# Edge plan by pairs of chunks, turns of three far and two near pairs, earlier plan rows and a split load of plan numbers

### What is the reference?

```python
def _L3_gnn_ref(x, edge_index, W1, b1, W2, b2, Wl, bl):
    row, col = (edge_index[0], edge_index[1])       # src, dst
    n, d = x.shape
    xc = x[row]
    xn = x[col]
    h = jax.nn.relu(xc @ W1[:d] + xn @ W1[d:] + b1)
    mask = jax.nn.sigmoid(h @ W2 + b2)[:, 0]
    seg_sum = jax.ops.segment_sum(mask, row, num_segments=n)
    w = mask / (seg_sum[row] + 1e-09)
    agg = jax.ops.segment_sum(w[:, None] * xn, row, num_segments=n)
    deg = jax.ops.segment_sum(jnp.ones_like(mask), row, num_segments=n)
    out_emb = jnp.where((deg > 0)[:, None], 0.5 * x + 0.5 * agg, x)
    return jax.nn.relu(out_emb @ Wl + bl)
edge_index = jnp.stack([src, dst])
...
x = _layernorm(x + _L0_gnn_ref(...)); x = _layernorm(x + _L1_gnn_ref(...)); x = _layernorm(x + _L2_gnn_ref(...))
x = _layernorm(x + _L3_gnn_ref(x, edge_index, ...))
```

### What was edited?

The plan is made from pairs of chunks instead of groups of four. A turn holds three far pairs, in two parts of four and two chunks, and two near pairs: ten chunks instead of twelve, six gathers instead of eight. Near pairs fill up to 409/1024 of all pairs (before: a third of the groups). A one-hot row load covers two chunks, so SyncE issues seven of them per turn instead of four, each of half the size, and three row-column loads instead of two. SyncE fetches the plan row for two turns on at the start of a turn instead of at its end. TensorE reads 3 plan numbers ahead of the first far part and 6 behind it, instead of 16 at once. VectorE clears the accumulator and makes `lo16` only after the row indices are staged. `plan_edges` forms its rows by 13 rounds of one-hots over 1664 slots, accumulated as short wide results on two or three partitions, and stores them with eight DMAs. The chunk keys (`keys`) are kept in SBUF for it.

```diff
-GROUPS = SC // 4
-TURNS = 104
-STEP_W = 36
+PAIRS = SC // 2
+TURNS = 280
+STEP_W = 32
...
 def plan_edges(nc, m):
...
+            for j in range(NJ):
+                if j >= 4:
+                    dve.wait_ge(s_summed, j - 3)
+                nc.vector.tensor_scalar(far_hot[:, j % 4, :], axis[:, 0:FS], slots[:, j, 1:2], None, ALU.is_equal)
+                nc.vector.tensor_scalar(near_hot[:, j % 4, :], axis[:, :], slots[:, j, 0:1], None, ALU.is_equal).then_inc(s_hot, 1)
+            dve.wait_ge(s_summed, NJ)
+            nc.vector.tensor_scalar(far_v[:, :].rearrange("r (a s) -> r a s", a=2), psf[0:2, :, 0:FH], none_at[0:2, 0:1], None, ALU.add)
+            for c, (c0, c1) in enumerate(CUTS):
+                nc.vector.tensor_scalar(near_e[:, c0 // 2:c1 // 2], psn[0:3, c, 0:c1 - c0:2], none_at[0:3, 0:1], None, ALU.add)
+                ins = nc.vector.tensor_scalar(near_v[:, c0:c1], psn[0:3, c, 0:c1 - c0], none_at[0:3, 0:1], None, ALU.add)
...
+            for j in range(NJ):
+                for a in (0, 1):
+                    ins = nc.tensor.matmul(psv[:, j, a:a + 1], slot[0:1, a, j * P:(j + 1) * P], one, start=True, stop=True)
...
+            for j in range(NJ):
+                pe.wait_ge(s_hot, j + 1)
+                for b in (0, 1):
+                    nc.tensor.matmul(psf[0:2, b, 0:FH], of_far[:, j, :], far_hot[:, j % 4, b * FH:(b + 1) * FH], start=j == 0, stop=j == NJ - 1)
+                for c, (c0, c1) in enumerate(CUTS):
+                    ins = nc.tensor.matmul(psn[0:3, c, 0:c1 - c0], of_near[:, j, :], near_hot[:, j % 4, c0:c1], start=j == 0, stop=j == NJ - 1)
...
 def edge_attention(nc, m):
+    FAR, NEARBY, KINDS = (0, 1), 2, (0, 1, 2)
+    SIZE, CHUNK, PAIR = (4, 2, 4), (0, 4, 6), (0, 2, 3)
+    CHUNKS, TWOS, FARS = 10, 5, 6
...
+                for q in range(TWOS):
+                    sp.dma_start(lo[:, h, q, :], rows_at(m.low_rows, base[q])).then_inc(s_low[h], 16)
+                for b, q in enumerate(twos(NEARBY)):
+                    sp.dma_start(rel[:, h, b, :], rows_at(m.near_rows, base[q])).then_inc(s_low[h], 16)
...
             def step(t, h, i, seen):
 
+                sp.wait_ge(s_read, t + 1)
+                sp.sem_inc(s_seen_sp, 1)
+                if seen >= 1:
+                    sp.wait_ge(s_read_pe, t)
+                sp.sem_inc(s_seen_sp, 1)
+                fetch_steps(t + 2, h)
                 sp.wait_ge(s_steps[1 - h], i * 16 + (16 + 16 * h))
...
                 then = fetch_rows(1 - h, 1 - h)
                 fetch_next(then, h, i)
-                sp.wait_ge(s_read, t + 1)
-                sp.sem_inc(s_seen_sp, 1)
-                if seen >= 1:
-                    sp.wait_ge(s_read_pe, t)
-                sp.sem_inc(s_seen_sp, 1)
-                fetch_steps(t + 2, h)
...
-                v = load(pe, 1 - h, 0, 16)
-                pe.sem_inc(s_read_pe, 1)
+                far, near = load(pe, 1 - h, 0, PAIR[NEARBY]), None
                 for g in KINDS:
-                    lookups(t, g, v[4 * g:4 * g + 4], v[12:16], seen)
+                    if g in FAR:
+                        lookups(t, g, far[PAIR[g]:PAIR[g] + SIZE[g] // 2], None, seen)
+                    else:
+                        lookups(t, g, near[0:SIZE[g] // 2], near[SIZE[g] // 2:], seen)
+                    if g == FAR[0]:
+                        near = load(pe, 1 - h, PAIR[NEARBY], TWOS + G - PAIR[NEARBY])
+                        pe.sem_inc(s_read_pe, 1)
                     if seen >= 1:
                         sums(t, g, 1 - h, seen)
...
-            nc.vector.memset(m.acc[:, :, :], 0.0)
-            dve.sem_inc(s_add, 16)
-            nc.vector.memset(near_x[:, :, :], 1.0)
-            nc.vector.memset(got[:, :, :, :, ROW:ROW + 4], 1.0).then_inc(s_ones, 1)
-            nc.vector.tensor_copy(lo16[:, :], m.slot_src[:, 0:SCP])
...
-            stage_rows(base[0:2], 0)
-            stage_rows(base[4:6], 1)
+            stage_rows(base, 0)
+            stage_rows(base[TWOS:], 1)
+            nc.vector.memset(near_x[:, :, :], 1.0)
+            nc.vector.memset(got[:, :, :, ROW:ROW + 4], 1.0).then_inc(s_ones, 1)
+            ch(nc.vector.tensor_copy(lo16[:, :], m.slot_src[:, 0:SCP]))
...
+            nc.vector.memset(m.acc[:, :, :], 0.0)
+            dve.sem_inc(s_add, 16)
             turns(dve, step, after=after)
```

More of the change, by code:

```diff
@@ L32 @@
 LEAST = 3
-GROUPS = SC // 4
-assert GROUPS * 21845 < 1 << 24
-TURNS = 104
-PLAN_ROWS = 212
-STEP_W = 36
+PAIRS = SC // 2
+TURNS = 280
+assert 3 * (TURNS - 2) >= PAIRS and (PAIRS + 5) * 10923 < 1 << 24
+PLAN_ROWS = 284
+STEP_W = 32
 ACT_FROM = 5
@@ L764, in plan_edges @@
 def plan_edges(nc, m):
-    BLK = [(b, min(P, GROUPS - b)) for b in range(0, GROUPS, P)]
-    NB4 = len(BLK)
+    NJ = SCP // P
+    FS, NS = 3 * TURNS, 4 * TURNS
+    FH = FS // 2
+    CUTS = [(c, min(c + 512, NS)) for c in range(0, NS, 512)]
     with ExitStack() as ctx:
@@ L772, in plan_edges @@
         sem = lambda n: nc.alloc_semaphore("pl_" + n)
[L773 to L788, removed]
@@ L789, in plan_edges @@
-        psn = ctx.enter_context(nc.psum_tensor("pl_near_ps", [P, 512], F32))
-        s_line, s_const, s_none, s_v, s_slots, s_values, s_hots, s_rows, s_plan, s_put = (
-            sem(n) for n in ("line", "const", "none", "v", "slots", "values", "hots", "rows", "plan", "put"))
+        line = sb("line", [1, SCP])
+        ordinal = sb("ordinal", [1, PAIRS])
+        narrow, upto, near, taken = (sb(n, [1, PAIRS]) for n in ("narrow", "upto", "near", "taken"))
+        to_near, to_far = sb("near_slot", [1, PAIRS]), sb("far_slot", [1, PAIRS])
@@ new lines, in plan_edges @@
+        slot = sb("slot", [1, 2, SCP])
+        filled, count_i = sb("filled", [1, 1]), sb("count_int", [1, 1], I32)
+        room, far_n, trips = sb("room", [1, 1]), sb("far_pairs", [1, 1]), sb("trips", [1, 1], I32)
+        column = sb("column", [P, NJ])
+        none_at = sb("none_at", [P, 1])
+        axis = sb("axis", [P, NS], F16)
+        slots = sb("slots", [P, NJ, 2])
+        of_far, of_near = sb("of_far", [P, NJ, 2], F16), sb("of_near", [P, NJ, 3], F16)
+        far_hot, near_hot = sb("far_hot", [P, 4, FS], F16), sb("near_hot", [P, 4, NS], F16)
@@ new lines, in plan_edges @@
+        far_v, near_v, near_e = sb("far_values", [2, FS], I32), sb("near_values", [3, NS], I32), sb("near_evens", [3, NS // 2], I32)
+        none = sb("none", [P, 4 * STEP_W], I32)
+        psv = ctx.enter_context(nc.psum_tensor("pl_values_ps", [P, NJ, 2], F32))
+        psf = ctx.enter_context(nc.psum_tensor("pl_far_ps", [P, 2, 512], F32))
+        psn = ctx.enter_context(nc.psum_tensor("pl_near_ps", [P, 3, 512], F32))
+        s_line, s_const, s_none, s_v, s_slots, s_values, s_hot, s_summed, s_plan, s_put = (
+            sem(n) for n in ("line", "const", "none", "v", "slots", "values", "hot", "summed", "plan", "put"))
@@ L795, in _ @@
         def _(sp):
-            sp.dma_start(line[:, :, :], m.chunk_lines[2 * CJ:5 * CJ, :].rearrange("(a j) p -> (a j p)", a=3).rearrange("(o a c) -> o a c", o=1, a=3)).then_inc(s_line, 16)
+            sp.dma_start(line[:, :], m.chunk_lines[4 * CJ:5 * CJ, :].rearrange("(o j) p -> o (j p)", o=1)).then_inc(s_line, 16)
             sp.wait_ge(s_none, 1)
-            sp.dma_start(m.plan.rearrange("(p r) w -> p (r w)", r=2), none[0:PLAN_ROWS // 2, :]).then_inc(s_put, 16)
+            sp.dma_start(m.plan.rearrange("(p r) w -> p (r w)", r=4), none[0:PLAN_ROWS // 4, :]).then_inc(s_put, 16)
             sp.wait_ge(s_put, 16)
             sp.wait_ge(s_plan, 1)
[L801 to L807, removed]
+            to = lambda first, c0, n, turns=TURNS: m.plan[first:first + turns, c0:c0 + n].rearrange("(o t) w -> o t w", o=1)
+            far = lambda r: far_v[r:r + 1, :].rearrange("o (t a) -> o t a", a=3)
+            close = lambda r: near_e[r:r + 1, :].rearrange("o (t k) -> o t k", k=2)
+            sp.dma_start(to(1, 0, 3), far(1)).then_inc(s_put, 16)
+            sp.dma_start(to(2, 16, 3), far(1)).then_inc(s_put, 16)
+            sp.dma_start(to(0, 21, 3), far(0)).then_inc(s_put, 16)
+            sp.dma_start(to(0, 26, 3, TURNS - 1), far(0)[:, 1:, :]).then_inc(s_put, 16)
+            sp.dma_start(to(1, 3, 2), close(1)).then_inc(s_put, 16)
+            sp.dma_start(to(2, 19, 2), close(1)).then_inc(s_put, 16)
+            sp.dma_start(to(1, 5, 4), near_v[2:3, :].rearrange("o (t k) -> o t k", k=4)).then_inc(s_put, 16)
+            sp.dma_start(to(0, 24, 2), close(0)).then_inc(s_put, 16)
+            sp.wait_ge(s_put, 144)
         @block.gpsimd
@@ L854, in _ @@
[L854 to L861, removed]
@@ L862, in _ @@
-            nc.vector.tensor_copy(plan[:, :, 8:16], close[:, :, 0:8])
-            nc.vector.tensor_scalar(plan[:, :, 16:18], far[:, :, :, 4], float(GROUPS), 4.0, ALU.add, ALU.mult)
-            nc.vector.tensor_scalar(plan[:, :, 18], close[:, :, 8], float(GROUPS), 4.0, ALU.add, ALU.mult).then_inc(s_plan, 1)
+            ch(nc.vector.tensor_scalar(slot[:, 1, 0:SC:2], to_far[:, :], -1.0, None, ALU.add))
```

(94 more changed lines are left out.)

134 lines of the change are left out of this document (62 added, 72 removed).

### What does the profiler show before the change?

How to read it: one execution, slowest core, us unless ns; L and a number is a source line. 1 busy time by engine, 2 the same in 40 slices (tenths; PEclk the granted TensorE clock), 3 DMA queues, 4 the chain that set the end, 5 groups by cost and what they waited for, 6 DMA issues and landing times. The chain is left out here.

```text
span 4226.5 us, 94148 instructions
## 1 busy us (share of the span) xinstructions
PE 3509.0 (83%) x20637; PEld 2395.8 (57%) x20638; DVE 2990.6 (71%) x11952; ACT 2187.8 (52%) x6957; POOL 1537.1 (36%) x1256
## 2 busy tenths in 40 slices
PE   5878882698888999995997898688888888888884
PEld 2377781333333444443445345588888888888883
DVE  8899987699888888885003001688878888887785
ACT  2178894266677787884002001455555555555554
POOL 0078884000000000001002001377777777777770
PEclk8955555799999999997999999899999999999996
DMA  2011113001111222221983885355555555555551
GB/s 49 1 11 16 15 16 83 10 35 44 62 72 80 86 98 94 99 88 65 328 304 131 304 304 197 121 151 151 151 150 150 152 154 151 151 151 150 150 149 41
DMA packets 276478, 498.31 MB, mean 118 GB/s; under 512 B 92441, under 2 KB 192944, under 8 KB 276256
## 3 DMA queue, kind: packets, MB, share of 16 engines
q1 hardware_dynamic: 209922, 347.11, 24.5%
q0 software_dynamic: 66336, 149.10, 13.0%
HBM read 391.18 MB, written 104.89 MB: 117 GB/s over the span
## 5 line engine op out<-in xcount | busy, mean ns | idle before, releaser
L1706 POOL DMA_INDIRECT xs<-edge_table,ea_row_stage x1088 | 1084.4, 997 | 347.7 <-issue 328.5
L1257 PE MATMUL a_agg_ps<-a_adj_ring,parts 128*128 128x512 f16 (+1 forms) x2548 | 523.9, 369 | 46.5 <-DMA a_adj_ring<-adjacency 46.5
L1926 ACT ACTIVATE slot_dst<-ea_onehot,ea_mask 128x128 f32<-128x128 f16 x1632 | 535.7, 399 | 13.2
L1056 PE MATMUL ab_agg_ps<-ab_adj_stage,parts 128*128 128x512 f16 x1911 | 531.4, 388 | 0.0
L1880 PE MATMUL ea_psz<-parts,ea_onehot_t 128*128 x2176 | 310.2, 287 | 200.6 <-issue 182.5
L1920 ACT ACTIVATE ea_mask<-ea_dot,b 128x4 f32<-128x4 f32 x408 | 121.3, 297 | 669.5 <-DVE slot_src L1831 657.8
L1397 POOL TENSOR_TENSOR parts<-xs,parts 128x896 f16<-128x896 f32 x7 | 13.2, 1881 | 1227.8 <-ACT parts L1391 1227.8
L441 POOL DMA_INDIRECT records<-both_parts,record_row x98 | 350.2, 3574 | 291.9 <-ACT both_parts L467 267.1
L1129 ACT ACTIVATE ab_src_off<-iota,ab_neg_src 128x128 f16<-128x128 f16 x712 | 282.2, 396 | 307.7 <-issue 141.2
L1891 PE MATMUL ea_psa<-xs,slot_dst 128*128 128x129 f32 x3264 | 438.6, 278 | 1.8 <-ACT slot_dst L1926 1.8
L1257 PEld LDWEIGHTS a_agg_ps<-a_adj_ring,parts 128*128 128x128 f16 x2548 | 242.2, 98 | 328.3 <-DMA a_adj_ring<-adjacency 47.3
(11 more groups left out here) (391 smaller groups left out, 6448.5 us busy)
## 6 DMA issues: line engine op xcount, KB each, us to landing
a_adj_ring<-adjacency SPq DMA_DIRECT2D x182, 896.0 KB, 4.6
ea_low_rows<-low_rows SPq DMA_DIRECT2D x411, 128.0 KB
adjacency<-ab_adj_stage SPq DMA_DIRECT2D x91, 512.0 KB, 2.6
adjacency<-ab_adj_stage SPq DMA_DIRECT2D x91, 384.0 KB, 2.3
ea_near_rows<-near_rows SPq DMA_DIRECT2D x137, 128.0 KB
xs<-edge_table,ea_row_stage POOLq DMA_INDIRECT x1088
edge_table<-vx SPq DMA_DIRECT2D x12, 512.0 KB, 2.9
ea_row_stage<-row_columns SPq DMA_DIRECT2D x272, 2.0 KB
```

The lines of the kernel that those rows point to most:

```text
L1056: ins = nc.tensor.matmul(agg_ps[:, :], lhs(r, t), stage[:, k, :], start=start and r == 0, stop=stop and r == parts - 1)
L1257: ins = nc.tensor.matmul(ps[:, h, 0:width], lhs(r, t), ring[:, g % SLOTS, k * DB:k * DB + width], start=t == 0 and r == 0, stop=t == NT - ...
L1706: nc.gpsimd.indirect_dma_start(got[:, h, g, k, 0:ROW], None, m.table, bass.IndirectOffsetOnAxis(ap=row_s[:, h, g, k:k + 1], axis=0)).then_ ...
L1926: ins = nc.scalar.activation(hot_m[:, g, k, :], hot[:, h, g, :, k], ACT.Copy, scale=mask[:, g, k:k + 1])
```

### What were the times without the change?

| | before |
|---|---|
| time, median of 3 runs | 4230.69 us (4224.89 to 4231.37) |
| profiled execution, its own time | 4228.22 us |
| span of the profiled execution | 4226.5 us |
| TensorE busy | 3509.0 us (83%) |
| VectorE busy | 2990.6 us (71%) |
| ScalarE busy | 2187.8 us (52%) |
| GpSimd busy | 1537.1 us (36%) |

### Faster or slower?

The edit hardly moved the run time (+0.25%).

The changed kernel takes 4238.32 us (median of 13 runs, 4229.95 to 4249.56) against 4229.63 us (14 runs). The ratio is 1.0025, with a 95% interval of 1.0016 to 1.0034: slower by a quarter of a per cent.

A forecast was written before the change was run, and what follows sets the result against it. The near chunks' loop, 8.5 to 9.0 us a turn, was taken to bound the edge stage. 4230.7 less 2 (turns) and 6 (start) plus 28 (plan stage), with a little for row-load waits, was given as 4248 us, range 4190 to 4300.

The forecast's parts named there:

- What set the turn before: Edge stage, old kernel: GpSimd sets the 10.4 us turn, each of eight gathers taking 0.997 us plus 0.3 us of issue.
- The main cause: Edge stage: six gathers would save GpSimd 155 us, but the near chunks' loop holds 162 turns at 8.75 us, 1418 against 1420.
- That the near loop hangs on no far chunk: Edge stage: the near chunks' loop, 4.4 us of lookups plus 4.47 us to the next, about 8.8 us, needs no far chunk.
- The step on the earlier plan row: Edge stage: earlier plan row and split load mostly remove TensorE idle time that the near loop or GpSimd would cover anyway.
- The start of the edge stage: Before the first gather: clearing the accumulator and the casts no longer stand ahead of it, saving about 6 us.
- The plan stage: Plan stage: longer one-partition lines, 26 transposing matmuls, 13 rounds of wide one-hots, seven evictions and eight stores cost 28 us more.
- The other side: Edge stage: near loop closes in 8.4 us with two chunks in the second far part, 4195 us; chance of faster 0.32.
- the waits on seven row loads: Edge stage: waits on seven row loads a turn instead of four, given only "a little" in the sum.

### Why was the prediction right in the time, and which of its steps were wrong?

**What set the turn before: right.** GpSimd did, with eight gathers of 0.997 us and 0.3 us of issue each. With six gathers a turn and the two others' rows replaced by constant data, the old kernel's turn fell from 10.43 to 9.61 us and its time by 116 us.

**The main cause: right, but not alone.** The forecast was that the six gathers of the new turn would not pay, because the loop of the four near chunks (4.4 us of lookups on TensorE, then sums, a copy, scores and new one-hots) closes at 8.5 to 9.0 us. The new turn is 8.76 us where GpSimd needs about 7.6 (six gathers of 0.96 us, each with 0.30 us of issue). Cutting turns to ten chunks while the near part stays at four makes 162 turns instead of 136, and 162 times 8.76 is the same 1420 us as 136 times 10.43. This, with a plan stage that is 19.5 us longer, is the measured outcome: 8.7 us more.

That the near loop sets the turn is shown by its shortest length, from one turn's first near lookup to the next turn's. It is 8.57 us, and 76 of the 103 turns between 3100 and 4000 us are within 0.05 us of it. It stayed 8.57 us when 0.89 us of TensorE's far lookups or 0.45 us of VectorE's far one-hots were left out, and fell to 8.22 us when 0.44 us of the near one-hots were. With SyncE relieved of two of its seven row loads, those 0.44 us took the turn from 8.64 to 8.40 us; the far lookups left out took it to 8.63.

What the forecast missed is that SyncE's chain lies right beside it. A turn now has seven row loads, three row-column loads and a plan-number load on SyncE, and its shortest turn is 8.29 us, met in 40 of 101 turns. Two row loads fewer saved 19 us: 97 of 105 turns were then within 0.05 us of 8.57. The 0.44 us of near one-hots saved only 14 us beside seven row loads and 38 us beside five. So the forecast turn of 8.75 us met 8.76 partly by luck: the near loop alone accounts for 8.57, and most of the rest is waits on SyncE's loads, which the turn's sum did not have.

**That the near loop hangs on no far chunk: not borne out.** The forecast took 4.47 us, from the near lookups' end to the next near lookups, out of one turn of the old kernel. That turn is one of the two shortest of the 87 between 3100 and 4000 us; the median is 6.06 us, with GpSimd's delay in it. Relieved of GpSimd by six gathers, the old kernel's twelve-chunk turn needs at least 4.94 us there and closes at 9.38. The changed kernel, whose second far part has two chunks instead of four, needs 4.13 us. In these rows the near chunks' copy and scores stand behind the far parts' work in the programs of ScalarE and VectorE. That this alone makes the difference was not tried; moving the near one-hots ahead of the second far part's scores, with nothing left out, delayed the near scores from 1.57 to 3.39 us behind the lookups and cost 84 us.

**The step on the earlier plan row: wrong.** It said that the earlier plan row and the split load "mostly remove TensorE's idle time that this loop or GpSimd would cover anyway". The old profile has this row's landing on SyncE's own chain, in a turn that GpSimd set: from its issue to the next row loads pass 2.96 us, of which 0.88 is the load of the plan numbers.

```profile
3604.35 0.28 SPq L1713 DMA_DIRECT2D ea_steps<-plan_rows  x1
3607.31 1.39 SPq L1720 DMA_DIRECT2D ea_low_rows<-low_rows  x3
```

In the new, shorter turn there is no room for it: with the plan row alone fetched at the end of the turn again, the kernel took 4364.17 us (one run), 126 us more. So this part of the change is what lets the new turn be as short as it is. The split load was not tried by itself.

**The start of the edge stage: wrong.** 6 us were to be saved by staging the row indices ahead of the clearing of the accumulator. The first gather does come 7.9 us after the first plan row instead of 13.7. But the clearing now runs while GpSimd gathers, and the fourth gather takes 7.53 us instead of 0.95. The fifth gather starts 20.0 us after the first plan row, and before it was 19.6. These are the rows of the changed kernel:

```profile
2719.41 7.53 POOL L1705 DMA_INDIRECT xs<-edge_table,ea_row_stage  x1 [0.30 <-issue]
2720.64 5.33 DVE L1861 MEMSET agg_t<- 128x6321 f32 x1 [1.27 <-issue]
...
2727.24 0.96 POOL L1705 DMA_INDIRECT xs<-edge_table,ea_row_stage  x1 [0.30 <-issue]
```

The gather ends 0.97 us after the memset, about the time that a gather usually takes, in every profile of the changed kernel and its variants (7530 to 7535 ns). By these rows the memset begins 1.24 us after the gather. But 1.27 us of idle time in front of it has no wait that the profile shows; if it belongs to the memset (see the last section), the memset begins at 2719.38, just ahead of the gather. The Trainium skill, "SBUF — State Buffer", section "Who interferes with whom", says that VectorE and GpSimd share a port pair under an exclusive lock, that in VectorE's two-port modes whoever issues first holds it for the whole instruction, and that a DMA seen to stall behind VectorE is one whose descriptors GpSimd generates. So read, the rows agree in the time. In which mode the memset works no run here shows, and that it holds the pair is not told apart from another cause.

**The plan stage: right in kind, too large in size.** 28 us were given and 19.5 measured. Up to the end of the transposing matmuls the stage grew by 10.2 us (it has line work on one partition, then 11.25 us for 26 matmuls, as 52 records). From there to the first eviction, with 13.7 us for the 13 rounds of wide one-hots, it took only 1.2 us longer than before, and from the first eviction on 8.1 us. The granted clock was 0.50 in the old stage's small matmuls, from which the forecast priced (6.3 us for 32 records, which are 16 matmuls), and in the 12 us before the rounds. It was 0.83 on average in the 14 us from 783 us: the first two rounds took 1.6 us each and the later ones 0.83.

**The other side.** The case against was a near loop that closes in 8.4 us, because the second far part has only two chunks, and a time of 4195 us. The direction is borne out (4.13 us from the lookups' end instead of 4.47 or 4.94), but the loop closes at 8.57. It took two row loads and 0.44 us less to reach 8.40 us and 4183.77 us.

**Sum.** 4248 us was forecast and 4238.32 measured. The terms given, 4230.7 less 2 and 6 and plus 28, make 4250.7, which is already more than 4248, so the waits on seven row loads had no term of their own in it. The 9.7 us between forecast and measurement are a balance of errors. The plan stage was over-counted by 8.5 us. From the first plan row to the last gather 8 us were to be saved and 4.5 were. What lies behind the last gather took 3.8 us less and small differences elsewhere 1.6, for which the forecast had no term.

**TensorE's busy share says little here.** It rose to 95% of the edge stage's window, and to 96% with two row loads fewer. With 77 us of it then taken away per 900 us, the time changed by 0.13%, within the intervals. The Trainium skill, "Perfetto Trace Analysis", section "Identifying the Most-Contended Engine", says that matmul busy share is a poor measure of how close a kernel is to its roofline, because pipelined matmuls look smaller in the trace, and uses the weight loads' busy share beside the share of peak arithmetic instead. No run here measures that distance. As to what set the turn, neither share told it: the weight loads' was 88% and fell to 79% at an unchanged turn.

### What carries over to other kernels?

Before making a turn smaller, find the loop that does not shrink with it: here the near part kept its four chunks, so shorter turns only meant more of them. When one engine is relieved, list every other chain per turn with its shortest observed length, the issuing engine's too: here two chains within 0.3 us of each other (8.57 and 8.29 us) hid each other's savings, and only a run that relieved both showed what either is worth. Take a loop's length from the shortest turn that comes back often, not from one turn. An operation moved within one engine's program may stay in the same loop, so follow the loop to the place where it lands.

### What did the runs show of the hardware that was not expected?

SyncE's load of plan numbers took 1.83 us for eight numbers, where it had taken 0.88 us for six. TensorE's load of sixteen took 1.11 us before. The views by source of before and after (min, median, max in ns):

```profile
L1674 SPq TENSOR_LOAD <-ea_steps x137: 721/883/917, 2690.6 to 4121.1; - x137
L1674 PEldq TENSOR_LOAD <-ea_steps x136: 1100/1107/1124, 2691.1 to 4121.0; - x136
```

```profile
L1670 SPq TENSOR_LOAD <-ea_steps x163: 1827/1833/1865, 2708.4 to 4131.9; - x163
```

The 0.95 us more a turn are as much as the two row loads that were left out (SyncE's shortest turn fell by 1.02 us with them), and they stand in SyncE's chain of 8.29 us. In the changed kernel TensorE's loads of three and six numbers took 0.77 and 1.47 us, and VectorE's of ten 1.07 us, so the time does not follow the count alone. Why was not tried.

VectorE's memset rows seem to read short, and the idle time in front of them is longer the longer the memset is. These rows of the changed kernel fill 1664 and 3328 elements a partition, and the clearing of the accumulator, shown above, 6321:

```profile
704.48 1.45 DVE L695 MEMSET slot_dst<- 128x1664 f32 x1 [0.30 <-issue]
755.34 2.83 DVE L825 MEMSET pl_slot<- 1x3328 f32 x1 [0.63 <-issue]
```

The clearing has 5.33 us and 1.27 us of idle time. Row and idle time together come to 1.05, 1.04 and 1.04 ns an element, the rows alone to 0.87, 0.85 and 0.84. That the idle time is part of the memset is read from this and was not tried by itself.
